# Moving the last shared block's up products from behind the experts to the front of them

### What does this kernel compute?

```python
buf = zeros((E, CAP, D)).at[e, posc].add(x_pairs)        # rows scattered to their experts
h = silu(einsum('ecd,eid->eci', buf, W1)) * einsum('ecd,eid->eci', buf, W3)
out = einsum('eci,edi->ecd', h, W2)                      # the experts
y = (out[e, posc] * w).reshape(T, K, D).sum(axis=1)      # gathered and combined
gs = silu(xt @ Ws1.T)                                    # shared expert: up products
us = xt @ Ws3.T
shared = (gs * us) @ Ws2.T                               # shared expert: down products
return y + shared
```

### Which lines change?

The 24 matmuls of block 3's up products, with their silu and their multiplication, move from the expert stage to the end of the routing stage, behind block 2. The four groups of down products, and their addition to the rows, stay at the end of the expert stage and no longer wait for the hidden values of their own stage. In the expert stage DVE now combines the four tiles in a plain loop, where it had the multiplications of block 3 between them.

```diff
--- before.py
+++ after.py
@@ -786,7 +786,7 @@
     _, down = weights(k.w_shared)
     outer.free(pe, ("down", n, i))
     for m in range(FM):
-        if i == 0:
+        if i == 0 and h_out is not None:
             pe.wait_ge(h_out, q + m + 1)
         mm = pe.matmul(k.ps[:, outer.bank(("down", n, i)), :], k.h_shared[n % 2][0:FROWS[m], m, i * P:(i + 1) * P],
                        down[0:FROWS[m], m, :], start=(m == 0), stop=(m == FM - 1))
@@ -843,6 +843,7 @@
         inner_n, outer_n = shared_tasks(n)
         turn_tasks += inner_n
         outer_tasks += outer_n + ([("before",)] if n == 0 else [])
+    turn_tasks += shared_tasks(NB - 1)[0]
     inner = Ring(k.sem, "inner", [4, 5, 6, 7], turn_tasks)
     outer = Ring(k.sem, "outer", [1, 2, 3, 0], outer_tasks)
     s = sems(k, "route", """bias_in logits_full logits_out rows_out silu_out h_out abs_in exp_out ln_in ln_out root_in
@@ -888,6 +889,8 @@
                     pe.wait_ge(s["abs_in"], 1)
                 for i in range(BT):
                     shared_down(k, pe, outer, n, i, s["h_out"], n * FM)
+            for m_ in range(FM):
+                shared_up(k, pe, inner, NB - 1, m_)
 
         @block.scalar
         def _(act):
@@ -911,6 +914,8 @@
                         act.wait_ge(s["root_in"], 1)
                         act.activation(score, tmp, ACT.Sqrt).then_inc(s["root_out"], 1)
                     shared_silu(k, act, inner, n, m_, s, q)
+            for m_ in range(FM):
+                shared_silu(k, act, inner, NB - 1, m_, s, (NB - 1) * FM + m_)
 
         @block.gpsimd
         def _(pool):
@@ -1030,6 +1035,8 @@
                     hidden(n, m_)
                 for i in range(BT):
                     add_shared(n, i)
+            for m_ in range(FM):
+                hidden(NB - 1, m_)
 
 
 def experts(k):
@@ -1038,10 +1045,8 @@
     nc, io, ps = k.nc, k.io, k.ps
     s = sems(k, "expert", "xt_out gu_full silu_out h_out down_full y_used")
     last_block = NB - 1
-    inner_tasks, outer_tasks = shared_tasks(last_block)
-    inner = Ring(k.sem, "last_inner", [4, 5, 6], inner_tasks)
+    _, outer_tasks = shared_tasks(last_block)
     outer = Ring(k.sem, "last_outer", [7, 0, 1, 2], outer_tasks)
-    shared = sems(k, "last_shared", "silu_out h_out")
     y_stored = k.y_stored
     up_bank, down_bank = [(4, 5, 6), (7, 0, 1)], (2, 3)
     quarters = P // SUB
@@ -1112,14 +1117,11 @@
             for e in range(1, NE):
                 up(e)
                 down(e - 1)
-            shared_up(k, pe, inner, last_block, 0)
             down(NE - 1)
-            for m in range(1, FM):
-                shared_up(k, pe, inner, last_block, m)
 
             pe.wait_ge(s["y_used"], ST * NE)
             for i in range(BT):
-                shared_down(k, pe, outer, last_block, i, shared["h_out"], 0)
+                shared_down(k, pe, outer, last_block, i, None, 0)
 
         @block.scalar
         def _(act):
@@ -1149,8 +1151,6 @@
                 silu(e)
                 store(e - 1)
             store(NE - 1)
-            for m in range(FM):
-                shared_silu(k, act, inner, last_block, m, shared, m)
 
         @block.vector
         def _(dve):
@@ -1175,11 +1175,8 @@
                                       ALU.mult).then_inc(s["h_out"], 1)
                 if e + 2 < NE:
                     turn(e + 2)
-            for m in range(FM):
-                shared_hidden(k, dve, inner, last_block, m, shared, m)
-                if m:
-                    for i in range(2 * (m - 1), 2 * m):
-                        combine(k, dve, i)
+            for i in range(BT):
+                combine(k, dve, i)
             normalise(k, dve, 0)
             for i in range(BT):
                 shared_add(k, dve, outer, last_block, i)
```

### Where does the old version spend its time?

How to read it: one execution, slowest core, us unless ns; L and a number is a source line. 1 busy time by engine, 2 the same in 40 slices (tenths; PEclk the granted TensorE clock), 3 DMA queues, 4 the chain that set the end, 5 groups by cost and what they waited for, 6 DMA issues and landing times. The chain is left out here.

```text
span 1170.1 us, 10302 instructions
## 1 busy us (share of the span) xinstructions
PE 1058.6 (90%) x3644; PEld 612.5 (52%) x3644; DVE 467.1 (40%) x944; ACT 286.7 (25%) x567; POOL 235.3 (20%) x266
## 2 busy tenths in 40 slices
PE   6799899999979999999989999997987349898998
PEld 3444444444456677777634444443333238774775
DVE  5585765355121111111033432203677826663000
ACT  2215233430001111111111112114753512443000
POOL 2112111002710000000027456422364410000000
PEclk9799999999989999999999999999999569999999
DMA  9600000211576666676243102000042364232440
GB/s 356 272 1 0 1 1 1 91 62 45 201 223 204 221 200 206 218 225 207 63 153 108 56 16 73 0 1 10 0 180 108 144 225 144 90 108 73 135 152 18
DMA packets 52851, 134.38 MB, mean 115 GB/s; under 512 B 5392, under 2 KB 21904, under 8 KB 49984
## 3 DMA queue, kind: packets, MB, share of 16 engines
q1 hardware_dynamic: 42640, 106.91, 27.5%
q0 software_dynamic: 5664, 18.35, 4.6%
q10 hardware_dynamic: 4496, 8.46, 1.9%
HBM read 95.69 MB, written 38.28 MB: 114 GB/s over the span
## 5 line engine op out<-in xcount | busy, mean ns | idle before, releaser
L1092 PE MATMUL ps<-arena 128*128 128x256 f32 (+1 forms) x768 | 171.0, 383 | 8.2 <-DVE arena L1162 8.2
L1092 PEld LDWEIGHTS ps<-arena 128*128 128x128 f32 (+1 forms) x768 | 140.8, 183 | 42.2 <-issue 15.8
L2087 PE MATMUL ps<-arena,xnt 128*128 128x256 f32 x448 | 101.7, 384 | 4.0 <-DVE arena L2244 2.8
L1174 DVE TENSOR_TENSOR arena<-ps,arena 128x256 f32<-128x256 f32 (+1 forms) x48 | 20.3, 423 | 204.2 <-ACT arena L1133 204.2
L2087 PEld LDWEIGHTS ps<-arena,xnt 128*128 128x128 f32 x448 | 85.6, 192 | 20.0 <-issue 5.8
L1211 POOL DMA_INDIRECT arena<-expert_out,small x32 | 34.1, 1066 | 279.9 <-DMA expert_out<-arena 270.9
L1107 PE MATMUL ps<-arena 128*128 128x512 f32 (+1 forms) x192 | 85.1, 592 | 0.0
L779 PE MATMUL ps<-xnt,arena 128*128 128x512 f32 (+1 forms) x192 | 83.5, 593 | 0.0
L1685 PE MATMUL ps<-arena 128*128 128x512 f32 x128 | 64.0, 644 | 13.1 <-DVE rows L1729 9.8
L461 PE MATMUL ps<-arena,xnt 128*128 128x512 f32 x128 | 58.3, 600 | 2.1 <-DVE arena L660 2.0
L1133 ACT ACTIVATE arena<-ps 128x256 f32<-128x256 f32 (+1 forms) x48 | 18.4, 383 | 169.0 <-PE ps L1092 169.0
(11 more groups left out here) (311 smaller groups left out, 1448.4 us busy)
## 6 DMA issues: line engine op xcount, KB each, us to landing
xnt<-in_chunks_dram SPq DMA_DIRECT2D x48, 512.0 KB, 3.5
arena<-in_w_expert_dram SPq DMA_DIRECT2D x16, 1408.0 KB, 6.1
arena<-in_w_expert_dram SPq DMA_DIRECT2D x16, 768.0 KB, 5.3
rows_kept<-rows SPq DMA_DIRECT2D x4, 2050.0 KB, 6.8
expert_in<-arena SPq DMA_DIRECT2D x1, 8192.0 KB, 33.9
arena<-expert_in SPq DMA_DIRECT2D x64, 128.0 KB, 6.6
expert_out<-arena ACTq DMA_DIRECT2D x16, 512.0 KB, 6.6
out_dram<-arena SPq DMA_DIRECT2D x16, 256.0 KB, 2.0
```

Of the source, the lines that this page charges most:

```text
L1092: mm = pe.matmul(ps[0:FROWS[m], up_bank[p][m], h * CAP:(h + 1) * CAP], w[:, j, lo:lo + FROWS[m]], k.xet[p][:, j, :], start=(j == 0), stop= ...
L2087: mm = pe.matmul(bank((what, i))[:, hh * SEL:(hh + 1) * SEL], chunk(what, i)[:, j, hh * P:(hh + 1) * P], ht[:, j, :], start=(j == 0), stop ...
```

### What were the times without the change?

| what | us |
|---|---|
| time, median of 3 runs | 1171.5 |
| lowest and highest of them | 1168.76, 1175.6 |
| the profiled execution, its own time | 1171.88 |
| its span in the profile | 1170.1 |
| PE busy, share of the span | 1058.6, 90% |
| DVE busy, share of the span | 467.1, 40% |
| mean granted clock of PE, share of full speed | 0.957 |

### Faster or slower?

New time over old: 1.0087, so slower.

| kernel | median us | lowest to highest | runs |
|---|---|---|---|
| before | 1171.50 | 1168.76 to 1178.76 | 7 |
| changed | 1181.81 | 1179.12 to 1186.00 | 7 |

The ratio is 1.0087, with a 95% interval of 1.0066 to 1.0107: the change makes the kernel 10.3 us slower (7.7 to 12.5 by the interval). The profiled execution of the changed kernel took 1184.67 us, with a span of 1182.9 us, so it is one of the longer ones of its seven.

A forecast was written before the change was run, and what follows sets the result against it. The prediction held the kernel PE-bound at both places except for one hole at each. Its terms, 15 lost at the front - 7.5 back - 2.5 clock + 1.5 clock, gave 6.5 us slower: 1178 us, between 1173.5 and 1183.5.

The forecast's parts named there:

- The first expert starts near 348.8, 15 us later: Ahead of the experts: moved matmuls last to about 346.3, then multiplication, stage boundary and transpose delay the first expert 15 us.
- the stage boundary, put at 0.4 us: Ahead of the experts, between the last multiplication (0.7 us) and the transpose (1.3 us): the boundary takes some 0.4 us.
- 2.5 us back by the clock at the front: First expert: it ran at 0.75 clock after its hole; with PE kept busy, 2.5 us come back.
- 7.5 us back behind the experts: Behind the experts: store, gathers and combining come 6.9 us earlier, and 0.67 us leaves DVE's chain; 7.5 us back.
- 0.67 was counted: Behind the experts: one multiplication of 0.67 us leaves DVE's chain.
- 1.5 us of loss by the clock behind the longer idle: Behind the experts: PE idles longer beside the gathers, and the lowered clock costs an estimated 1.5 us.
- The other side that the prediction named: Clock fully back at front, free at back, gathers some 3 us sooner: near 1173 us, unchanged; within 0.5% had chance 0.37.

### Why was the prediction right, and which of its terms were not?

The forecast was 6.5 us slower, 1178 us between 1173.5 and 1183.5, made of 15 us lost at the front, 7.5 won at the back, 2.5 won and 1.5 lost by the clock. The kernel took 1181.8 us, 10.3 us more than before. The direction and the mechanism were right. Four of its sizes were off, and their errors partly cancelled.

The main cause: more TensorE work was moved to the front than TensorE was idle there, and its absence at the back shortened the path by far less. Ahead of the experts TensorE was idle for 8.2 us, of which the last 3.1 were a stage boundary and a transpose by VectorE (DVE) that come behind any work; the up products take 20.8 us (325.34 to 346.1), and the first expert can begin only 3.8 us behind them. With the front alone (the up products computed at both places) the kernel took 1186.7 us, 16.3 more than before. Behind the experts only a third of that work stood ahead of the last expert's down products, and so on the path; the other two thirds ran while the gathers were under way, where TensorE had time. With those up products left out altogether the kernel took 1164.2 us, 6.2 us less than before. The two together give 10.1 us, and the change measured 10.3. With only the first third moved to the front the kernel was 3.8 us faster: that part delays the first expert by only 2.7 us, and it is all that was on the path.

Point by point:

- "The first expert starts near 348.8, 15 us later": it started at 349.91, 16.0 later. The mis-sized term is the stage boundary, put at 0.4 us. From DVE's last instruction of the old stage to its first of the new one 1.69 us passed, in the changed kernel, with the front alone, and with one third at the front. Some 0.4 is what the next boundary takes, where no semaphores are cleared: there 0.47 us pass from DVE's last addition to TensorE's first instruction (628.05 to 628.52). At this one the program has two barriers of all engines and a clearing of semaphores between them. The kernel before paid the same 1.69: its last issue of a load ahead of the boundary ended at 330.79, and the transposes began at 332.48.
- "2.5 us back by the clock at the front": the first activation of the first expert moved by 14.86 us where its first matmul moved by 16.03, so 1.2 came back. TensorE still waits 3.81 us there, and its mean clock in the next 11 us was 0.86, not 1 (0.75 before). The Trainium skill says of the gate (TensorE: Matmul & The Clock Gate, Part 1: The HAM clock gate) that "the default state is throttled, and activity releases the throttle"; the trace agrees, with 0.78 in the stretch of 28.5 us that holds the idle time at the back, and 1.00 there once matmuls that nobody reads kept TensorE busy.
- "7.5 us back behind the experts": 6.9 came from the slice that no longer stands ahead of the down products, as forecast, and 1.1 where 0.67 was counted: DVE's chain from its first combining to its additions became 0.8 us shorter (13.72 to 12.89), and it began 0.3 us sooner behind the first gather; 8.0 in all.
- "1.5 us of loss by the clock behind the longer idle": 0.5 in the changed kernel's profile, about 1.2 in that of the kernel without the up products. With matmuls that nobody reads filling that idle time the kernel took 1181.5 us, against 1181.8: no time that the medians can show came back.
- The other side that the prediction named, gathers that land sooner, did not come but for 0.3 us: DVE's first combining began 8.4 us behind the first gather (612.68 less 604.27), where it had been 8.7.

With the terms as measured the sum up to the next stage is 16.03 - 1.17 - 7.97 + 0.49 = 7.4 us, which is just below the interval of the change (7.7 to 12.5). That this is so near to the 6.5 forecast is partly luck: 1.0 more at the front and 1.3 less from the clock there stand against 0.5 more from the back and 1.0 less lost by the clock behind it. What the medians have beyond 7.4, some 3 us, was in no term of the forecast and stays open; the forecast's range was wide enough to hold it. In the one pair of profiled executions, where it is 5.4 us, it goes with spells of lower clock in later stages. Two of those stages' groups of matmuls, the 128 of the third layer's last products and the 448 of the last layer, together took 165.7 us in the profile of the kernel before, 172.5 in that of the changed kernel, and 167.1, 169.2, 169.3 and 170.4 in the four others. The kernel that was 3.8 us faster is the one with 170.4, so in these six profiles the spells do not follow the measured gain or loss; in its own profile it was 6.8 us ahead of the kernel before at the first K products of the next stage (632.06 against 638.81), and 3.4 at the last store; whether the changed kernel has more of them on average, a single profile of each does not show. The same section of the Trainium skill's page says that the gate's watching does not begin anew with a kernel, so that its transitions fall differently from run to run; the scatter of the six profiles, each of another kernel, agrees with that and does not prove it.

### What carries over to other kernels?

Work moved into an idle stretch of an engine is free only up to the length of that stretch, less whatever must follow in series before the next consumer can start; here 8.2 us were idle, 20.8 were put in, and 3.8 us of multiplication, stage end and transpose had to follow, so that only some 4.4 were free. To see how much is free, look past the idle engine's own wait: when did the last of the other engines end its work for the stage? Before moving a whole group, ask which part of it stands on the path where it is now: only a third of it did, and moving that third alone turned a loss of 10 us into a gain of 4. Two kernels, with the work at both places and at neither, split such a move into its cost and its gain; here 16.3 and 6.2 us, which add up to the whole.

### What did the runs show of the hardware?

A stage boundary with two barriers and the clearing of semaphores between them cost 1.69 us from the end of the engine that came last to DVE's first instruction behind it, the same in the kernel before, the changed one, the one with the front alone and the one with a third; the next boundary, without the clearing, cost 0.47 us from DVE's last instruction to TensorE's first. No run took the clearing away, so whether it or the second barrier makes the difference is not shown. A spell of lower clock behind a wait of the same length (2.76 us) came in some executions and not in others: the same 16 matmuls of the last layer took 6.72 us in the changed kernel's profile, at a granted clock of 0.54, and 3.71 at 1.00 in that of the kernel before; of the four other profiles three show 3.71, among them the one in which TensorE was kept busy behind the experts, and the one with the up products at both places shows 5.25.
